# Cross-attention with a routed FFN on one core: the output projection joined to the attention's block, and x normalised inside the attention's passes

**Trace summary.** The page is one execution under the profiler, slowest core; times in us unless marked ns, Lnnn a source line. Parts: engine busy times, 40 slices in busy tenths (PEclk is TensorE's granted clock), DMA queues, the critical chain, the costliest instruction groups (busy, mean ns, idle before and its releaser), DMA issues. The chain is left out here.

```text
span 2684.0 us, 43324 instructions
## 1 busy us (share of the span) xinstructions
PE 2487.8 (93%) x15584; PEld 2201.2 (82%) x15584; DVE 2010.8 (75%) x3843; ACT 1760.5 (66%) x3166; POOL 566.0 (21%) x691
## 2 busy tenths in 40 slices
PE   2699999999999999999999999999986788799998
PEld 2689989988998998899889889988975567688886
DVE  5589979978997997899799789978975686552222
ACT  3478958877885887788688778867874653111110
POOL 0013212321231132123113202321420012240110
PEclk7799999999999999999999999999998889899999
DMA  8402122130312323031322212232227556410100
GB/s 321 177 27 93 36 100 91 46 117 13 99 43 101 89 46 109 19 101 40 107 81 52 70 57 100 41 108 78 49 49 250 207 182 212 131 49 15 48 32 16
DMA packets 143464, 241.56 MB, mean 90 GB/s; under 512 B 33139, under 2 KB 69523, under 8 KB 138645
## 3 DMA queue, kind: packets, MB, share of 16 engines
q1 hardware_dynamic: 129268, 202.58, 24.1%
q0 software_dynamic: 9136, 21.55, 2.9%
q10 hardware_dynamic: 4848, 14.70, 1.4%
HBM read 177.77 MB, written 61.00 MB: 89 GB/s over the span
## 5 line engine op out<-in xcount | busy, mean ns | idle before, releaser
L633 DVE TENSOR_TENSOR b_ptlo<-b_ps,b_pthi 128x512 fp32r<-128x512 f32 x1024 | 657.9, 682 | 88.8 <-ACT b_pthi L566 76.6
L566 ACT ACTIVATE b_pthi<-b_ps 128x512 fp32r<-128x512 f32 x1024 | 595.8, 598 | 141.7 <-PE b_ps L730 113.3
L730 PE MATMUL b_ps<-ident,b_probs 128*128 128x128 f32 x4096 | 593.3, 273 | 5.7 <-DVE b_ptlo L633 4.3
L745 PE MATMUL b_ps<-b_pthi,b_vs 128*128 128x256 f32 x2048 | 586.2, 312 | 6.0 <-DVE b_ptlo L633 6.0
L555 ACT ACTIVATE b_probs<-b_probs,b_lowest 128x1024 f32<-128x1024 f32 x512 | 585.0, 1143 | 8.2 <-DVE b_lowest L620 8.0
L745 PE MATMUL b_ps<-b_ptlo,b_vs 128*128 128x256 f32 x2048 | 520.8, 280 | 0.0
L730 PEld LDWEIGHTS b_ps<-ident,b_probs 128*128 128x128 f32 x4096 | 473.5, 140 | 46.7 <-DVE b_ptlo L633 10.1
L745 PEld LDWEIGHTS b_ps<-b_pthi,b_vs 128*128 128x128 f32 x2048 | 386.1, 189 | 14.6 <-DVE b_ptlo L633 9.3
L745 PEld LDWEIGHTS b_ps<-b_ptlo,b_vs 128*128 128x128 f32 x2048 | 388.3, 190 | 5.2
L620 DVE CUSTOM_DVE_ANT_0 b_probs<-b_ps,b_mask_add,b_lowest 128x1024 f32<-128x1024 f32 x256 | 327.5, 1279 | 30.3 <-DVE b_lowest L620 28.1
L710 PE MATMUL b_ps<-b_ks,b_qhi 128*128 128x512 f32 x1024 | 329.8, 403 | 8.2 <-DVE b_lowest L620 8.2
(11 more groups left out here) (179 smaller groups left out, 3587.7 us busy)
## 6 DMA issues: line engine op xcount, KB each, us to landing
raw<-ctxT SPq DMA_DIRECT2D x18, 1024.0 KB, 5.6
b_mask_in<-mask SPq DMA_DIRECT2D x64, 256.0 KB, 3.7
b_raw<-ctxT SPq DMA_DIRECT2D x16, 1024.0 KB, 6.9
w_hi_heads<-w_split SPq DMA_DIRECT2D x8, 1536.0 KB, 8.6
w_lo_heads<-w_split SPq DMA_DIRECT2D x8, 1536.0 KB, 12.0
a_xin<-x SPq DMA_DIRECT2D x8, 1024.0 KB, 6.9
xnT<-a_xt ACTq DMA_DIRECT2D x8, 1024.0 KB, 4.2
b_raw<-xnT SPq DMA_DIRECT2D x8, 1024.0 KB, 6.6
```

Of the source, the lines that this page charges most:

```text
L566: act.activation(pthi[:, g % RING, :], ps[:, TB + g % TBANKS, :], ACT.Copy).then_inc(pt_hi, 1)
L633: dve.tensor_tensor(ptlo[:, g % RING, :], ps[:, TB + g % TBANKS, :], f32(pthi[:, g % RING, :]), ALU.subtract).then_inc(pt_lo, 1)
L730: last = pe.transpose(ps[:, TB + g % TBANKS, m * NB + nt * P:m * NB + (nt + 1) * P], probs[:, j % 2 * NT + nt, col:col + P], ident[:, :])
L745: last = pe.matmul(ps[:, OB, 0:NB], vs[:, 2 * d + m, j % HALF, :], pt[:, v % RING, m * NB:(m + 1) * NB], start=(d == 0 and m == 0 and pt i ...
```

**Starting point.**

- time, median of 3 runs: 2689.26 us (2688.52 to 2690.1)
- the profiled execution: 2685.69 us, span 2684.0 us
- TensorE (PE) busy: 2487.8 us, 93% of the span
- VectorE (DVE) busy: 2010.8 us, 75%
- ScalarE (ACT) busy: 1760.5 us, 66%
- GpSimd (POOL) busy: 566.0 us, 21%
- mean granted clock of TensorE: 0.969

**Computes.**

```python
# x (4, 1024, 512), context (4, 2048, 512), mask (4, 1024, 2048), all float32 but the mask
def xattn(x, context, mask, Wq, Wkv, Wo):            # 8 heads of 64
    q = (x @ Wq).reshape(B, N, H, D).transpose(0, 2, 1, 3)
    kv = (context @ Wkv).reshape(B, M, 2, H, D).transpose(2, 0, 3, 1, 4)
    attn = jnp.einsum('bhnd,bhmd->bhnm', q, kv[0]) * SCALE
    attn = jax.nn.softmax(jnp.where(mask[:, None], attn, -jnp.inf), axis=-1)
    out = jnp.einsum('bhnm,bhmd->bhnd', attn, kv[1])
    return out.transpose(0, 2, 1, 3).reshape(B, N, C) @ Wo

x = x + xattn(layernorm(x), ctx, mask, Wq, Wkv, Wo)
x = x + ffn(layernorm(x), ...)   # a light FFN for all tokens, a heavy one for 512 routed tokens a batch
```

**Change tried.**

`prepare` is gone as a block. Its work goes into `attend_and_project`: the first half's weights are loaded in three parts and split on ScalarE and VectorE ahead of the first pass; the second half's come in 12 pieces that GpSimd splits in the first 12 blocks of the first pass. In every even pass the two chunks of x are loaded as rows into the raw buffers of their chunks, get their moments and are normalised in place by VectorE, are transposed by TensorE into the score banks, copied back over the rows by ScalarE, and stored to `xnT` for the odd pass. `project_out` becomes programs that each engine runs behind the last pass in the same block, with its buffers laid over those that are dead by then; Wo takes the place of the next pass's first chunk in the last blocks, and the first chunk of `attT` is loaded and split by GpSimd in blocks 8 to 11 of the last pass. `light_and_route` and `heavy` keep their work; some of their buffers have other places.

```diff
-def prepare(nc, x, wq, wkv, ctxT, xnT, w_split, first_w, first_raw, consts):
...
+W_PIECES, HEAVY_PIECES = 3 * KT, 2 * D * FH // (P * PW)
+LAST_W_PIECE = W_PIECES - 1
+PIECES_AT = [tuple(range(W_PIECES)) + (13, 15)]
+PIECES_AT += [tuple(range(0, BLOCKS, 2)) + (BLOCKS - 1,)] * 6
+PIECES_AT += [tuple(range(0, BLOCKS, 2))]
...
+    def on_pe(pe):
+        pe.wait_ge(attention.x_lo, attention.wo_split)
+        pe.wait_ge(o_first_lo, KT)
+        pe.wait_ge(attention.maxed, attention.all_maxed)
+        for c in range(LCHUNKS):
+            u = c % 2
+            if c:
+                pe.wait_ge(o_is_lo, c)
+            if c == 1:
+
+                pe.wait_ge(attention.pt_lo, attention.all_turned)
+                pe.wait_ge(attention.o_copied, attention.all_copied)
...
+    def first_load(sp):
+
+        for s in range(2):
+            sp.wait_ge(attention.o_stored[s], attention.stored_by_pass * HALVES)
+        sp.dma_start(o_raw[0][:, :, :], rows_by_tile(attT[:, 0:CH], KT)).then_inc(o_loaded[0], 16)
+
+    def first_split(pool, k):
+
+        pool.wait_ge(o_loaded[0], 16)
+        pool.tensor_scalar(o_hi[0][:, k, :], o_raw[0][:, k, :], 1.0, 0.0, ALU.mult, ALU.add).then_inc(o_first_hi, 1)
+        pool.wait_ge(o_first_hi, k + 1)
+
+        pool.tensor_tensor(o_lo[0][:, k, :], o_raw[0][:, k, :], f32(o_hi[0][:, k, :]),
+                           ALU.subtract).then_inc(o_first_lo, 1)
...
+            load_raw_weights(1)
+            load_chunk(0, 0, 0)
+            load_raw_weights(2)
+            load_chunk(0, 0, 2)
+            load_raw_weights(0)
+            load_chunk(0, 0, 3)
+            load_chunk(0, 0, 1)
...
+                    if j == 2 and it == PASSES - 1:
+
+                        sp.wait_ge(x_lo, 1 + it * CHUNKS + 5)
+                        sp.dma_start(raw_0[:, :, :], rows_by_tile(wo, KT)).then_inc(raw_loaded[0], 16)
+                        sp.wait_ge(tile_done, 4 + PASSES * TILES)
+                        following.first_load(sp)
...
+                if it % HALVES == 0:
+                    chunk_hi(act, it, 1, range(KT))
+                    split_hi(act, it, 0)
+                    deviation(it, 2)
+                    split_hi(act, it, 1, 0, 2)
+                    copy_turned(it, 2)
+                    chunk_hi(act, it, 2, range(KT))
+                    deviation(it, 4)
+                    split_hi(act, it, 1, 2, 4)
+                    chunk_hi(act, it, 3, range(KT))
+                    split_hi(act, it, 2)
+                    copy_turned(it, 4)
...
+            def moments(it, c):
+                rows, nth = raws[RAW_SLOT[c]], nth_of_rows(it, c)
+                dve.wait_ge(raw_loaded[RAW_SLOT[c]], loads_of(it, c))
+                for t in range(4):
+                    last = dve.bn_stats(out=stats[:, t, :], in_=rows[:, t, :])
...
+            def normalise(it, c):
+                rows, nth = raws[RAW_SLOT[c]], nth_of_rows(it, c)
+                dve.wait_ge(sd_done, nth + 1)
+                dve.reciprocal(rstd[:, :], sd[:, :]).then_inc(rstd_done, 1)
+                dve.wait_ge(rstd_done, nth + 1)
+                for t in range(4):
+                    last = dve.tensor_scalar(rows[:, t, :], rows[:, t, :], mv[:, t, 0:1], rstd[:, t:t + 1],
+                                             ALU.subtract, ALU.mult)
+                last.then_inc(normed, 1)
...
+                if it % HALVES == 0:
+                    chunk_lo(dve, it, 1, range(KT))
+                    moments(it, 2)
+                    split_lo(dve, it, 0)
+                    normalise(it, 2)
+                    moments(it, 4)
+                    split_lo(dve, it, 1, 0, 2)
+                    chunk_lo(dve, it, 2, range(KT))
+                    split_lo(dve, it, 1, 2, 4)
+                    normalise(it, 4)
+                    for c in range(2, CHUNKS - 1):
+                        chunk_lo(dve, it, c + 1, range(KT))
+                        split_lo(dve, it, c)
...
+            def turn_rows(it, c):
+                nth = nth_of_rows(it, c)
+                pe.wait_ge(normed, nth + 1)
+
+                pe.wait_ge(maxed, 2 + it * QK)
+                if nth:
+                    pe.wait_ge(x_copied, nth * KT)
+                for k in range(KT):
+                    for t in range(4):
+                        last = pe.transpose(ps[:, SB + k, t * P:(t + 1) * P],
+                                            raws[RAW_SLOT[c]][:, t, k * P:(k + 1) * P], ident[:, :])
+                last.then_inc(x_turned, 1)
...
-                for c in range(CHUNKS - 1):
+                project(it, 0)
+                project(it, 1, 0, 2)
+                if it % HALVES == 0:
+                    turn_rows(it, 2)
+                project(it, 1, 2, 4)
+                project(it, 2)
+                if it % HALVES == 0:
+                    turn_rows(it, 4)
+                for c in range(3, CHUNKS - 1):
                     project(it, c)
                 project(it, CHUNKS - 1, 0, 3)
...
+            following.pe(pe)
+    return light_w, x1
```

More of the change, by code:

```diff
@@ L15 @@
+from collections import namedtuple
 from contextlib import ExitStack
@@ new lines, with project_out, on_sp, load_o @@
+Attention = namedtuple("Attention", "x_lo wo_split scored all_scored maxed all_maxed pt_lo all_turned "
+                                    "o_copied all_copied o_stored stored_by_pass piece_stored all_pieces")
+def project_out(nc, ctx, x, attT, rt, w1, w2, z_rows, scores, bufs, attention, consts):
+    eps = consts["eps"]
+    w1_hi, w1_lo, w2_hi, w2_lo = bufs.light_w
+    x1, x_in, z, w1_raw, w2_raw, rt_all, junk = bufs.x1, bufs.x_in, bufs.z, bufs.w1_raw, bufs.w2_raw, bufs.rt, bufs.junk
+    wo_hi, wo_lo = bufs.xs[:, 0, 0], bufs.xs[:, 0, 1]
+    o_raw = (bufs.o_raw, bufs.raw_0)
+    o_hi, o_lo = (bufs.o_hi, bufs.xs[:, 1, 0]), (bufs.o_lo, bufs.xs[:, 1, 1])
+    total, neg_mean, square, sd, norm, along, rstd, norm_x, norm_min, inv_norm, gain, shift = bufs.columns
+    ps = bufs.ps
+    sem = lambda name: ctx.enter_context(nc.semaphore("c_" + name))
+    passed = sem("passed")
+    w_loaded = [sem(f"w_loaded{n}") for n in range(2)]
+    rt_loaded, w_is_hi, w_is_lo = sem("rt_loaded"), sem("w_is_hi"), sem("w_is_lo")
+    o_loaded = [sem(f"o_loaded{u}") for u in range(2)]
+    x_loaded = [sem(f"x_loaded{u}") for u in range(2)]
+    o_is_hi, o_is_lo, projected, x1_done = (sem(n) for n in ("o_is_hi", "o_is_lo", "projected", "x1_done"))
+    mean_done, along_done, squared, sd_done = (sem(n) for n in ("mean_done", "along_done", "squared", "sd_done"))
+    scaling, scaled, z_done = (sem(n) for n in ("scaling", "scaled", "z_done"))
+    z_stored = [sem(f"z_stored{u}") for u in range(2)]
+    o_first_hi, o_first_lo = sem("o_first_hi"), sem("o_first_lo")
+    x_rows = x.rearrange("b n d -> (b n) d")
+    weights = ((w1_raw, w1_hi, w1_lo), (w2_raw, w2_hi, w2_lo))
+    def on_sp(sp):
+        def load_o(c):
+            if c == 1:
+                sp.wait_ge(attention.x_lo, attention.wo_split)
+            elif c == 2:
+                sp.wait_ge(o_first_lo, KT)
+            elif c > 2:
+                sp.wait_ge(o_is_lo, c - 2)
+            for s in range(2):
+                sp.wait_ge(attention.o_stored[s], attention.stored_by_pass * HALVES * (c // X_CHUNKS + 1))
+            sp.dma_start(o_raw[c % 2][:, :, :], rows_by_tile(attT[:, c * CH:(c + 1) * CH], KT)
+                         ).then_inc(o_loaded[c % 2], 16)
+        def load_x(c):
+            if c >= 2:
+                sp.wait_ge(x1_done, (c - 1) * TILE)
+            sp.dma_start(x_in[:, c % 2], rows_of(x_rows, c)).then_inc(x_loaded[c % 2], 16)
+        def store_z(c):
+            sp.wait_ge(z_done, c + 1)
+            sp.dma_start(rows_of(z_rows, c), z[:, c % 2]).then_inc(z_stored[c % 2], 16)
+        sp.wait_ge(attention.scored, attention.all_scored)
+        load_x(0)
+        load_o(1)
+        load_x(1)
+        sp.wait_ge(attention.maxed, attention.all_maxed)
+        sp.dma_start(rt_all[:, :], rt.rearrange("(a d) -> a d", a=1).partition_broadcast(P)
+                     ).then_inc(rt_loaded, 16)
+        load_o(2)
+        load_o(3)
+        sp.dma_start(w1_raw[:, :, :], rows_by_tile(w1, KT)).then_inc(w_loaded[0], 16)
+        sp.dma_start(w2_raw[:, :, :], rows_by_tile(w2, ML)).then_inc(w_loaded[1], 16)
+        for c in range(LCHUNKS):
+            if c + 2 < LCHUNKS:
+                load_x(c + 2)
+            if c + 4 < LCHUNKS:
+                load_o(c + 4)
+            store_z(c)
+        for u in range(2):
+            sp.wait_ge(z_stored[u], 16 * LCHUNKS // 2)
+    def on_act(act):
+        def weight_hi(n):
+            raw, hi, lo = weights[n]
+            act.wait_ge(w_loaded[n], 16)
+            act.activation(hi[:, :, :], raw[:, :, :], ACT.Copy).then_inc(w_is_hi, 1)
+        def split_hi(c):
+            act.wait_ge(o_loaded[c % 2], (c // 2 + 1) * 16)
+            if c >= 2:
+                act.wait_ge(projected, (c - 1) * TILE)
```

(185 more changed lines are left out.)

381 lines of the change are left out of this document (136 added, 245 removed).

**After the run.** The edit saved 1.6% of the run time.

The changed kernel takes 2643.56 us (median of 4 runs, 2640.84 to 2644.6) against 2688.89 us before on the same chip: a ratio of 0.9837, with an interval of 0.9822 to 0.9852. It is faster, by 45 us or 1.6%; forecast were 89 us or 3.3%.

A forecast was written before the change was run, and what follows sets the result against it. TensorE was taken to set the time in the attention's eight passes and the output projection. From 2689 us, less 86 (start) and 30 (end), plus 24 (x's batches) and 3 (weight pieces), gave 2600 us, range 2588 to 2618.

The forecast's parts named there:

- The two gains: TensorE's waits at the start and ahead of the output projection mostly go: 86 us and 30 us less.
- the price inside the eight passes of the attention: Added work in the passes: 24 us for x's batches and 3 us for the first pass's weight pieces.
- The start: Before the first pass: first product at 13 us instead of 98.83 us, 86 us less.
- The end: Ahead of the output projection: TensorE's 32.8 us wait for c_o_lo shrinks, 30 us off.
- The transposes: Transposes of x, 32 in each of four batches, add 4.1 us a batch on TensorE.
- The stalls in the even passes: VectorE's and ScalarE's added work fits; in-order queues let TensorE stand 1 to 3 us a batch.
- worse stalls: In the even passes, stalls of 8 us a batch would give 2625 us; no separate chance given.
- The odd passes: Passes without work on x: the prediction has no term for added time there.
- A piece in every block of the first pass: Chain by SyncE, GpSimd and DRAM, splitting a weight piece per block, is about a block long: 3 us added.
- The clock: Rival: uninterrupted work lowers TensorE's mean grant to 0.95; passes grow 95 us, about 2695 us; chance of slower 0.02.

**Why the prediction was wrong.**

The forecast was 2600 us in a range of 2588 to 2618; measured were 2643.56 us. The kernel got faster as forecast, by 1.6% where 3.3% were forecast. The two gains were right; the price inside the eight passes of the attention was 27 us in the forecast and 84 us on the chip. **The main cause of the outcome:** moving the preparation of x and the output projection into the attention's block took 88.2 us and 32.9 us of TensorE's waiting off, and 84 us came back in the eight passes. Of these 15.5 us are the transposes of x. Most of the rest is TensorE waiting, and working at its lower clock behind the waits, for splits and masks that the new order of the in-order queues made late: its waits for splits of keys are 39.9 us in the passes (5.9 us before), its waits behind late masks 10.6 us (none before). With three changes of that order alone, and no work less, the kernel took 2596.19 us: 47 of the 84 us went.

That this lies near the 2600 us of the forecast doesn't bear the forecast out. It was made for the kernel without these changes, and it had no term for most of what they removed.

- **The start: right.** The forecast let the first product come at 13 us, 86 us earlier. It came at 10.63 us, 88.2 us earlier.
- **The end: right.** The forecast took 30 us off the 32.8 us wait ahead of the output projection. 32.9 us went, and 1.8 us came back as the wait for the second chunk's split.
- **The transposes: right.** 4.1 us a batch were forecast, from the time of eight transposes; 16 of them take 1.91 to 1.97 us, two such groups a batch, 3.9 us.
- **The stalls in the even passes: the step that failed, first part.** The forecast said that VectorE's and ScalarE's added work fits and costs TensorE 1 to 3 us of stalls a batch. By busy time it fits. (The 203.68 us of VectorE's work that the forecast read stand over 241.6 us, a stretch that reaches 5 us into the next pass; that changes little.) But the projections of the even passes (0, 2, 4 and 6) grew by 6.8, 13.4, 10.6 and 7.0 us, which is 5.6 us a batch beside the transposes. The forecast named worse stalls here, 8 us a batch, as a way to end at 2625 us; this came in part. In pass 2 TensorE stands 7.75 us, once, for the low part of a key tile: ScalarE's and VectorE's queues both have the late second context chunk ahead of that tile's split, and VectorE's has 2.9 us of x's moments besides. Then TensorE runs at 1.2 GHz for some us (four matmuls in 2.04 us, for 1.07 to 1.10). With the moments moved behind that split alone, the wait fell from 7.75 to 3.8 us; the time, 2638.51 us, does not stand clear of the changed kernel's. The page "PSUM — Partial Sum Buffer" of the Trainium skill, under "Engine vs sequencer instructions", says that VectorE's queue is strictly first in, first out; the trace agrees, with the split at 538.53 us behind the moments at 535.63 us.
- **The odd passes: the step that failed, second part, as the forecast put them at nothing.** They have no work on x added, and their projections grew by 9.1, 3.9, 3.3 and 4.0 us, 20.3 us in all. The second chunk of context, 1 MB, is used 9.2 us after its issue in pass 3, where it was 5.4 us before (8.5 to 9.2 us over the passes, for 5.2 to 8.2 us). In the kernel before, SyncE stood until 9 us after that issue, waiting for the last piece of weights to be split, and this kept the masks and the next chunks off the DMA engines. The change put that store into the next pass, and the loads moved up beside the chunk. With that chunk issued ahead of the piece, and the others held until it is in, the projections of passes 3, 5 and 7 took 53.1 us each and the kernel 2634.4 us. In these three passes the chunk is issued within 0.2 us of the pass's start with and without that edit, so it is the other loads beside it that made it late.
- **A piece in every block of the first pass: the step that failed, third part.** The forecast saw that the chain by SyncE, GpSimd and DRAM, which splits a piece of weights, is as long as a block and put 3 us on it. The chain closes on itself: SyncE's queue has a block's reciprocals behind a piece, and GpSimd's has the next piece behind the work that waits for these reciprocals. Its round took 12.4 to 16.3 us against a block of 11.4 us, and a lag that grows with each block is paid once the slack is used: VectorE waited 7.34 and 5.35 us for masks, the blocks took 200.9 us for 183.3, and the second pass's projections 63.2 us for 54.1. With the piece's store and load behind the reciprocals in the same queue, and all pieces still split, these were 183.8 and 53.1 us and the kernel took 2617.05 us. That is 26.5 us, the largest single part: 17 us in the first pass's blocks and 10 us in the second pass's projections. The 10 us are not all of this chain, as the same edit freed the second pass's context chunk of its company. The page "DMA: Bandwidth & Descriptors" of the Trainium skill, under "Anatomy of one DMA", puts about 2.0 us of fixed time on a transfer that GpSimd issues. The stores and loads of this chain are issued by SyncE, and the trace shows a time of the same size for them, with 1.8 us from the issue of a piece's second store (102.76 us) to the load that waits for it (104.59 us), and some rounds longer (3.35 us at 160.05 us).
- **The clock: the rival that would have made it slower didn't come.** It supposed that TensorE, working without a break, would be granted 0.95 of its clock, at a cost of 95 us; 1900 us of passes at 0.95 would be 100 us longer. In the passes the granted clock is 1.00 where TensorE works through, over 23 us stretches of the first pass and the 183 us of a later pass's blocks; it falls behind waits, to 0.85 over the 23 us that hold the wait of 6.30 us.

What stays open: in the passes from the second to the last the 16 blocks take 1.2 us more than before (8.3 us in all), and they do so in all four experiments. A part shows at each pass's end, where VectorE's split of a 128x512 tile took 1.20 us (at 518.17 us) instead of 0.68 us while GpSimd split a weight piece (517.07 to 518.83 us), and TensorE then waited 0.98 us; this is so at six pass ends, in the kernel before at one. And in the kernel with all three changes the even projections still take 61.6 to 63.2 us against 54 to 58 before; 3.9 us are transposes, up to 3.35 us the wait for the normalised rows. The 3.9 us that the kernel gained behind the attention weren't followed either.

**What to carry to other kernels.**

When independent work is folded into a loop that is bound by another engine, don't ask only whether the busy time fits: for each in-order queue, list what now stands ahead of the instruction that the bound engine waits for, and when the transfers land that it needs. A wait in a DMA queue that looks idle may be what keeps other loads off a transfer on the path; take it away only with something else that holds them back. And a chain that is a little longer than the period it must keep (12.4 to 16.3 us for 11.4 us here) is not nearly free: its lag adds up until the slack is gone. Look for a loop through two in-order queues, and put what has a deadline (masks, reciprocals) ahead of what has none (weight pieces).

**What was unexpected in the hardware.**

- A transfer of 1 MB took 5.5 to 5.7 us from issue to use with the masks and other chunks held back (5.2 to 8.2 us in the kernel before, where they came later too), and 8.5 to 9.2 us beside 0.5 MB of masks and 2 MB of chunks that were issued 4 to 6 us after it.
- Behind a wait of 7.75 us TensorE came back at its lower clock, 1.2 GHz: four matmuls of 128x512 in 2.04 us for 1.07 to 1.10, and a granted clock of 0.85 over the next 20 us. Behind a wait of 3.71 us four took 1.52 us. The length of the wait doesn't settle it: with only the moments moved, four took 1.17 us behind a wait of 3.71 us, and with only the first pass's pieces moved, 2.05 us behind one of 3.95 us.
- VectorE's subtraction of a 128x512 tile took 1.20 to 1.23 us instead of 0.68 us at the six pass ends where GpSimd split a weight piece at the same time.
